# Score matmuls over 128 rows with two query tiles a batch in place of a third stack, and experts 6 and 7 loaded last

## What was changed

Each batch parity now has two query tiles of 128 partitions, qs[0] and qs[1], and one key tile. In qs[hp] only the half of head hp of a pair holds queries; the other half is zero, so that every score matmul contracts all 128 rows. There are two such sets in place of three stacks; qs[1] lies where the third stack lay and reaches over the same region of experts 6 and 7. Stack 2 is written once the transposed scores of batch 0 are done, and stack 3 once those of batch 1 are. Experts 6 and 7 load after the last transposed score.

```diff
@@ -108,8 +108,9 @@
         whi = sb("whi", [P, 4, KC, D], F32R)
         wlo = sb("wlo", [P, 4, KC, D], F32R)
         stack_at = top[0]
-        qs = [sb(f"qs{i}", [P, NG, L], F32R) for i in range(2)] + [at("qs2", [P, NG, L], F32R, late_w01)]
-        ks = [sb(f"ks{i}", [P, NG, L], F32R) for i in range(2)] + [at("ks2", [P, NG, L], F32R, late_w01 + 8192)]
+        qs = [[sb(f"qs0{i}", [P, NG, L], F32R) for i in range(2)],
+              [at(f"qs1{i}", [P, NG, L], F32R, late_w01 + 8192 * i) for i in range(2)]]
+        ks = [sb(f"ks{i}", [P, NG, L], F32R) for i in range(2)]
         va = sb("va", [P, 3, QT, HEADS, 32], F32)
         hhi = sb("hhi", [P, KC, L], F32R)
         hlo = sb("hlo", [P, KC, L], F32R)
@@ -310,24 +311,25 @@
 
         def stack_rows(engine, b, hp):
 
-            if b >= 3:
-                engine.wait_ge(t_ps, NG * (b - 2))
-                for row in range(3, 3 + 2 * RS, RS):
-                    engine.dma_start(qs[b % 3][HR * hp + row:HR * hp + row + 1, :, :].bitcast(F32),
-                                     qs[b % 3][HR * hp + row + 2 * RS:HR * hp + row + 2 * RS + 1, :, :].bitcast(F32)
-                                     ).then_inc(stack_in[hp][b % 2], 16)
+            to_q, to_k = qs[hp][b % 2], ks[b % 2]
+            if b >= 2:
+                engine.wait_ge(t_ps, NG * (b - 1))
+                for row in range(RS - 1, 3 * RS - 1, RS):
+                    r, zero = HR * hp + row, HR * (1 - hp) + row
+                    engine.dma_start(to_q[r:r + 1, :, :].bitcast(F32),
+                                     to_q[zero:zero + 1, :, :].bitcast(F32)).then_inc(stack_in[hp][b % 2], 16)
             else:
                 engine.wait_ge(qs_zero_ok, 1 + b)
                 engine.wait_ge(ks_ones_ok, 1 + b)
-            for dst, kind, row in ((qs, 0, 0), (qs, 0, 1), (qs, 1, 2), (ks, 2, 0), (ks, 2, 2), (ks, 3, 1)):
+            for dst, kind, row in ((to_q, 0, 0), (to_q, 0, 1), (to_q, 1, 2), (to_k, 2, 0), (to_k, 2, 2), (to_k, 3, 1)):
                 engine.wait_ge((qhi_ok, qlo_ok, khi_ok, klo_ok)[kind], b + 1)
                 r = HR * hp + row
-                engine.dma_start(dst[b % 3][r:r + HR - RS + 1:RS, :, :].bitcast(F32),
+                engine.dma_start(dst[r:r + HR - RS + 1:RS, :, :].bitcast(F32),
                                  qk[:, kind, hp, :].bitcast(F32)).then_inc(stack_in[hp][b % 2], 16)
 
         def stacked(b):
 
-            return 96 * (b // 2 + 1) + (32 if b == 3 else 0)
+            return 96 * (b // 2 + 1) + (32 if b >= 2 else 0)
 
         def qk_columns(w, i, m):
 
@@ -383,7 +385,7 @@
                     sp.wait_ge(ready, b + 1)
                     for hp in range(2):
                         r = HR * hp + RS - 1 + RS * i
-                        sp.dma_start(qs[b % 3][r:r + 1, :, :].bitcast(F32),
+                        sp.dma_start(qs[hp][b % 2][r:r + 1, :, :].bitcast(F32),
                                      mneg[NG * hp:NG * hp + NG, i, :].bitcast(F32)).then_inc(m_in[p], 16)
 
             def experts(first, n):
@@ -393,7 +395,6 @@
 
             stack(0)
             stack(1)
-            stack(2)
             maxima(0)
 
             sp.wait_ge(pad_ok, 2)
@@ -411,14 +412,16 @@
             for i in range(4):
                 sp.dma_start(gates[:, i], mod_d[i].partition_broadcast(P)).then_inc(gates_in, 16)
             for b in range(B):
-                if b == 1:
-                    stack(3)
-                if b == B - 1:
-                    sp.wait_ge(t_ps, NG * (B - 1))
-                experts(2 * b, 2)
+                if b < B - 1:
+                    experts(2 * b, 2)
+                if b + 2 < B:
+                    stack(b + 2)
                 if b + 1 < B:
                     maxima(b + 1)
 
+
+            sp.wait_ge(t_ps, NG * B)
+            experts(NE - 2, 2)
 
             def load_wex(half):
                 if half == 0:
@@ -494,7 +497,8 @@
                                     pattern=[[-1, P]], channel_multiplier=1).then_inc(ident_ok, 1)
             def zero_qs(i):
 
-                nc.gpsimd.memset(qs[i][:].bitcast(F32), 0.0).then_inc(qs_zero_ok, 1)
+                nc.gpsimd.memset(qs[0][i][:].bitcast(F32), 0.0)
+                nc.gpsimd.memset(qs[1][i][:].bitcast(F32), 0.0).then_inc(qs_zero_ok, 1)
 
             def rsqrt(ln, b):
 
@@ -513,7 +517,6 @@
             rsqrt(0, 1)
             pool.wait_ge(h1n_ok, 2)
             zero_qs(1)
-            zero_qs(2)
 
 
             for t, pattern, base, mult in ((iota8[:], [[1, NE]], 0, 0), (region[:], [[B * L, NE]], 0, 0),
@@ -543,7 +545,7 @@
                     last = nc.gpsimd.tensor_tensor(xs[:, QT * b + t, :], xs[:, QT * b + t, :], gbo[:], ALU.add)
                     link(last)
                 pool.sem_inc(xb_ok, 1)
-            stack(3)
+            stack(2)
 
             def keep_h2(b):
                 pool.wait_ge(h2_ok, b + 1)
@@ -563,6 +565,8 @@
             for b in range(B - 1):
                 rsqrt(1, b)
                 keep_h2(b)
+                if b == 0:
+                    stack(3)
                 route(b)
 
 
@@ -711,7 +715,6 @@
                 nc.scalar.activation(mrow[32 * n:32 * n + B, :], ps_s[0][32 * n:32 * n + B].rearrange("p a b -> p (a b)"),
                                      ACT.Copy).then_inc(mrow23_ok, 1)
             split_weights(3)
-            fill_ks(2)
             keep_qk(1)
             modulate(2)
             keep_qk(2)
@@ -1257,11 +1260,10 @@
                     pe.wait_ge(stack_in[1][p], stacked(b))
                 if 16 * b + u >= 2:
                     pe.wait_ge(mx_ok, 16 * b + u - 1)
-                r = HR * hp
                 for i in range(2):
                     g = 2 * gg + i
-                    last = nc.tensor.matmul(ps_s[hp][:, i, :], qs[b % 3][r:r + HR, g, P * qt:P * qt + P],
-                                            ks[b % 3][r:r + HR, g, :], start=True, stop=True)
+                    last = nc.tensor.matmul(ps_s[hp][:, i, :], qs[hp][p][:, g, P * qt:P * qt + P], ks[p][:, g, :],
+                                            start=True, stop=True)
                 last.then_inc(s_ps, 1)
 
             def maxima(b):
@@ -1283,11 +1285,9 @@
                 if u >= 2:
                     pe.wait_ge(exp_ok, u - 1)
                 for hp in range(2):
-                    r = HR * hp
                     for kc in range(QT):
-                        last = nc.tensor.matmul(ps_t[g % 2][:, hp, L * kc:L * kc + L],
-                                                ks[b % 3][r:r + HR, g, P * kc:P * kc + P],
-                                                qs[b % 3][r:r + HR, g, :], start=True, stop=True)
+                        last = nc.tensor.matmul(ps_t[g % 2][:, hp, L * kc:L * kc + L], ks[p][:, g, P * kc:P * kc + P],
+                                                qs[hp][p][:, g, :], start=True, stop=True)
                 last.then_inc(t_ps, 1)
 
             def weighted(b, n):
```

## What the kernel has to compute

```python
mod = (silu(c) @ wmod).reshape(4, 6, 1, -1)
sa, ca, ga, sb, cb, gb = (mod[:, i] for i in range(6))
# ga and gb keep their sign and are at least 0.25 in size
h = layernorm(x) * (1 + ca) + sa
q, k, v = (h @ W + b for W, b in ((Wq, bq), (Wk, bk), (Wv, bv)))   # 16 heads of 16
a = softmax(einsum('blhd,bLhd->bhlL', q, k) / 16)
x = x + ga * (einsum('bhlL,bLhd->blhd', a, v) @ Wo + bo)
h = layernorm(x) * (1 + cb) + sb
top2 = top_k(h @ gate, 2)                   # softmax over the two chosen
y = sum(weight[e] * ((silu(h @ w0[e]) * (h @ w1[e])) @ wo[e]) for e in top2)
out = x + gb * y
```

## Baseline

| what | value |
|---|---|
| median of 3 runs | 332.0 us (331.19 to 334.04) |
| the profiled execution's own time | 328.6 us |
| its span in the trace | 326.8 us |
| mean granted TensorE clock over the span | 0.851 |
| TensorE busy | 247.4 us (76%) |
| VectorE busy | 216.2 us (66%) |
| ScalarE busy | 142.6 us (44%) |
| GpSimd busy | 135.9 us (42%) |
| chain that ended last, by engine | TensorE 40%, DMA 21%, VectorE 18%, issue 8%, GpSimd 5%, ScalarE 4% |

### Its profile

The page is one execution under the profiler, slowest core; times in us unless marked ns, Lnnn a source line. Parts: engine busy times, 40 slices in busy tenths (PEclk is TensorE's granted clock), DMA queues, the critical chain, the costliest instruction groups (busy, mean ns, idle before and its releaser), DMA issues.

```text
span 326.8 us, 5259 instructions
## 1 busy us (share of the span) xinstructions
PE 247.4 (76%) x1528; PEld 188.8 (58%) x1529; DVE 216.2 (66%) x473; ACT 142.6 (44%) x213; POOL 135.9 (42%) x137
## 2 busy tenths in 40 slices
PE   7682686867869796686449886999999999999200
PEld 5661564437546564354337665888887888877100
DVE  3876497654884778545667897687877777783041
ACT  6661114362434244265055844566474756652000
POOL 5296030058100401131433176657566665753321
PEclk9997595697995587989577997999999999999855
DMA  6755355792930520251718103243332324233261
GB/s 222 261 142 150 96 154 162 232 344 61 278 123 32 187 78 32 66 198 40 253 33 272 53 2 63 37 65 42 57 49 49 55 43 65 37 62 36 22 202 65
DMA packets 33845, 36.11 MB, mean 110 GB/s; under 512 B 10864, under 2 KB 26944, under 8 KB 33824
## 3 DMA queue, kind: packets, MB, share of 16 engines
q1 hardware_dynamic: 27360, 25.58, 24.9%
q0 software_dynamic: 6464, 10.28, 15.7%
HBM read 22.78 MB, written 6.60 MB: 90 GB/s over the span
## 4 chain that ended last, share of the span: by engine, by line
PE 40%; DMA 21%; DVE 18%; issue 8%; POOL 5%; ACT 4%; SPq 1%; POOLq 0%; ACTq 0%; DVEq 0%
PE ps_t L1213 14%; DMA mixture_sums<-ys,ets 14%; PE ps_s L1500 6%; PE ps_pv L1301 5%; DVE mx L882 4%; PE ps_s L1263 3%; PE ps_t L1288 3%; DMA xg<-h_rows,etg 2%; POOL routed L559 2%; PE ps_pv L1492 2%; PE ps_w L1213 1%; PE ps_w L1310 1%; DMA acc<-mixture_sums 1%; DMA w_raw<-L_attn_Wq 1%; PE ps_w L1348 1%
## 5 line engine op out<-in xcount | busy, mean ns | idle before, releaser
L587 POOL DMA_INDIRECT mixture_sums<-ys,ets x23 | 49.4, 2147 | 40.7 <-DMA mixture_sums<-ys,ets 27.7
L1135 DVE TENSOR_TENSOR elo<-w,ehi 128x1024 fp32r<-128x1024 f32 x46 | 55.8, 1220 | 8.5 <-ACT ehi L756 7.4
L882 DVE TENSOR_REDUCE mx<-ps_s 128x2 f32<-128x512 f32 x64 | 41.1, 683 | 11.9 <-PE ps_s L1263 11.9
L756 ACT ACTIVATE ehi<-w 128x1024 fp32r x46 | 46.0, 1055 | 0.8 <-issue 0.8
L1500 PE MATMUL ps_s<-wex,iT 128*128 x184 | 45.4, 391 | 0.9 <-DVE iT L1120 0.9
L664 ACT ACTIVATE probs<-ps_t 128x1024 f32<-128x1024 f32 x32 | 31.8, 1026 | 32.3 <-PE ps_t L1288 32.3
L1213 PE MATMUL ps_t<-ehi,xhi 128*128 128x512 f32 x92 | 38.7, 421 | 0.0
L1500 PEld LDWEIGHTS ps_s<-wex,iT 128*128 128x128 f32 x184 | 34.2, 195 | 5.1 <-issue 1.1
L1213 PE MATMUL ps_t<-ehi,xlo 128*128 128x512 f32 x92 | 36.7, 399 | 0.0
L1213 PE MATMUL ps_t<-elo,xhi 128*128 128x512 f32 x92 | 36.3, 395 | 0.0
L762 ACT ACTIVATE act<-ps_t 128x512 f32<-128x512 f32 x23 | 13.7, 597 | 49.3 <-PE ps_t L1213 49.3
(11 more groups left out here) (178 smaller groups left out, 443.2 us busy)
## 6 DMA issues: line engine op xcount, KB each, us to landing
w<-L_ffn_w_kernel SPq DMA_DIRECT2D x16, 512.0 KB, 7.1
wex<-L_ffn_wo_kernel SPq DMA_DIRECT2D x8, 512.0 KB, 5.4
gates<-mod_scratch SPq DMA_DIRECT2D x4, 512.0 KB, 5.7
wmod_sb<-L_wmod SPq DMA_DIRECT2D x3, 512.0 KB, 4.5
qs<-qk SPq DMA_DIRECT2D x12, 128.0 KB, 2.9
ks<-qk SPq DMA_DIRECT2D x12, 128.0 KB, 4.2
qs<-qk POOLq DMA_DIRECT2D x12, 128.0 KB, 2.9
ks<-qk POOLq DMA_DIRECT2D x12, 128.0 KB, 3.6
```

What stands on the lines that cost most here:

```text
L587: nc.gpsimd.indirect_dma_start(out=acc_d, out_offset=bass.IndirectOffsetOnAxis(ap=ets[par][:, TOK:TOK + 1], axis=0), in_=ys[par][:], in_of ...
L756: nc.scalar.activation(ehi[par][:, k, :], w01[:, bass.ds(e, 1), k, :], ACT.Copy).then_inc(ehi_ok, 1)
L882: nc.vector.reduce_max(mx[:, b % 2, qt, NG * hp + 2 * gg:NG * hp + 2 * gg + 2], ps_s[hp][:], AX.X).then_inc(mx_ok, 1)
L1135: nc.vector.tensor_tensor(elo[par][:, k, :], w01[:, bass.ds(e, 1), k, :].rearrange("p e f -> p (e f)"), ehi[par][:, k, :].bitcast(F32), AL ...
```

## Timing with the edit

Change in run time: +3.7%.

The change made the kernel slower. Its median is 343.74 us (343.32 to 345.15, 4 runs) against 331.6 us (329.88 to 334.04, 4 runs). The ratio is 1.0368, with a 95% interval of 1.0295 to 1.0441, or 12.2 us. The profiled execution took 343.78 us, with a span of 342.0 us. Its span is 15.2 us longer than the one before, while the medians lie 12.1 us apart: the profiled execution of the kernel before was 3 us faster than its median. So a difference between the two traces is good to about 3 us.

What follows compares the result with a forecast made beforehand. Attention was taken as a chain from engine to engine, TensorE most often in it, bound by when a batch's stack is ready. Terms: 6.5 + 1 + 2 - 6 = +3.5 us, giving 335.5 us, between 327 and 343 us.

Steps and rivals of the forecast that it cites:

- The direction: Whole kernel: slower, by 3.5 us; chances 0.22 faster by over 1%, 0.30 within 1%, 0.48 slower by over 1%.
- The first border: Between batches 0 and 1: late second half of stack 2 delays ScalarE's eviction some 8 us, 6.5 us on the path.
- The second border: Stack 3 waits for batch 1's transposed scores; eight issues and the landing need about 8 us, a loss of 1 us.
- Experts 6 and 7 late: After attention: loading these weights late should hide behind the routing, with no loss counted.
- Side by side no longer: Score matmuls: the two heads of a pair no longer run side by side in the array, 2 us lost.
- the clock: TensorE in attention: matmuls over the full array may keep the granted clock higher, credited with 6 us gained.
- The strongest other side: Clock stays near full through all of attention, returning some 15 us instead of 6, ending at 326.5 us; no separate chance.

## Afterwards

### Why the prediction was wrong

The prediction was 335.5 us with a range of 327 to 343; the kernel took 343.74 us. The direction was right, but the loss was 12.2 us instead of 3.5.

The main cause is the first border of batches, between batch 0 and batch 1. Stack 2 has to be written there into a buffer that has just come free, and its second half came late twice over: GpSimd issued it behind twelve additions, and expert weights filled the DMA engines beside it. With GpSimd's half issued ahead of the additions, the ratio to the kernel before fell from 1.0368 to 1.0183 (6.1 us of 331). With the weights of experts 0 to 3 held back as well until the stack had landed, it fell to 1.0043 (another 4.6 us). The stretch from batch 0's last transposed scores to batch 1's first went from 26.7 to 20.1 and then to 16.5 us, as long as before the change. So the first border cost 10.8 us of the 12.2.

Step by step:

- **The first border, predicted 6.5 us, measured 10.8 us.** This is the step that failed. The mechanism was the one described (the queue order on GpSimd, the half complete at about 86 us, ScalarE's eviction of q and k held up), and the eviction did start at 86.52 us. The size was wrong for two reasons. First, the loss was counted from the old timetable. In the traces batch 1's first transposed scores started 7.6 us later than before (92.26 against 84.63), which is near the predicted 6.5, but TensorE had reached the border 2.6 us earlier (65.54 against 68.16 us). GpSimd's half waited for the gate rows and the additions and not for TensorE, so this gain was turned into waiting, and the border grew by 10.2 us. Second, the expert load wasn't seen. SyncE used to issue stack 3 there, and that held the load of experts 2 and 3 back to 83.05 us. With stack 3 moved away the load was issued at 73.57 us, and the half landed 5.1 us after its last issue, where 3.6 had been predicted. That the half was complete at 86 us as predicted is partly luck: it started 1.8 us earlier than predicted (77.20 against 78.97) and took 1.5 us longer to land. With that load held back it landed after 2.5 us and the border was 3.2 us shorter in the trace (23.5 us), though the kernel's time, 342.94 us, can't be told from 343.74. With 64-row matmuls the same hold took the landing from 7.7 to 2.7 us and the kernel from 350.67 to 344.11 us, clear of the noise. The start at the border is itself uncertain: the kernel with that load held back does the same work up to it and reached it at 68.38 us, so the 2.6 us rest on one pair of traces. The Trainium skill, page "DMA: Bandwidth & Descriptors", section "Issuing engines are not separate DMA queues", says that DMAs started by the scalar, sync or GpSimd engine run on the same 16 DMA engines and interleave. The traces agree: GpSimd's half and SyncE's weights were under way together, at a DMA share of 1.02 (all engines busy) from 74 to 82 us in the changed kernel:

```profile
74.00:82.00 8.00, 4.77 (x30) 4.56 (x29) 0.00 (x0) 0.00 (x0) 6.43 (x12) 0.83 1.02 320
```

- **The second border, predicted 1 us, measured 3.2 us.** With stack 3 alone held back in the kernel before, until the transposed scores of batch 1 were done, the ratio was 1.0098 (1.0055 to 1.0141). The prediction allowed 8 us for eight issues and a landing, of which the 6.6 us that TensorE took to get to batch 3 anyway would hide most; in the changed kernel the half of SyncE took 10.9 us, from 110.18 to 121.07, as its key DMAs were only issued by 116.62.
- **Experts 6 and 7 late, predicted hidden, measured 2.6 us.** With these weights loaded late and nothing else changed, the ratio was 1.0078 (1.0039 to 1.0116). In that trace no wait for the weights themselves stands between 150 and 190 us. But the scatter of the routing entries landed 5.2 us after its last issue instead of 2.7, with the DMA engines 0.54 busy instead of 0.20 from 160 to 170 us, and the first gather waits for it; in the changed kernel it was 4.4 us (175.05 to 179.49). That the late loads slow the scatter is read from these traces and not shown by a run of its own.
- **Side by side no longer (+2 us) and the clock (-6 us), together -4 us; measured -3.8 us.** With nothing changed but the contraction (a kernel whose scores mix the two heads), the ratio was 0.9884 (0.9792 to 0.9976). The sum came out within this interval, 0.8 to 6.9 us, and the two terms weren't measured apart. The clock did rise, from 0.66 to 0.79 between 28 and 68 us. Part of this gain lay where the changed kernel now waits: from the last transposed scores of batch 1 to the first of batch 2 it was 11.4 us before (100.84 to 112.24), 9.1 us with 128 rows alone (98.85 to 107.98), and 14.4 us in the changed kernel (110.15 to 124.55). The price of the contraction itself: at a granted clock of 1.00, four transposed score matmuls took 0.51 us before and eight 0.74 us, so four more took 0.23 us; with 128 rows it was 0.63 and 1.10 us, so four more took 0.47 us. The Trainium skill, page "TensorEngine Tiling (Array Packing)", section "Theoretical Speedup", gives up to a factor of 2 for two tiles where a dimension is 64 or less. These rows agree, with a factor of 2.0 for each further four and 1.5 for a whole group of eight, and yet the 128-row form won here over the whole kernel. A group of four in the kernel before, and a group of eight in the changed one:

```profile
65.30 0.51 PE L1288 MATMUL ps_t<-qs,ks 64*128 64x256 f32 x4
```

```profile
156.98 1.10 PE L1289 MATMUL ps_t<-qs,ks 128*128 128x256 f32 x8
```

The terms measured one by one add up to 10.8 + 3.2 + 2.6 - 3.8 = 12.8 us, against 12.2 us measured. Each is uncertain by 1 to 3 us, so that agreement is no closer than this. How much of the first border is queue order and how much is DMA traffic depends on the order in which they are taken away, as each hides behind the other: of the 26.7 us between the transposed scores, holding experts 2 and 3 alone took away 3.2 us, issuing the half first alone 6.6 us, and the half first with experts 0 to 3 held 10.2 us. In the kernel before, with three stacks and 64 rows, holding back stack 2 alone cost only 5.4 us (1.8 to 8.9); there the load of experts 2 and 3 stayed behind stack 3, at 94.30 us, and the half landed 2.7 us after its last issue.

The strongest other side, a clock near full through all of attention that returns 15 us, didn't come: with the contraction alone changed, the clock from 28 to 155 us was 0.87, up from 0.77, and the gain was 3.8 us.

### What to carry to other kernels

When a buffer is given up, look at each queue that refills it: what stands ahead of the refill on the queue that issues it, and which large loads move forward because something that used to hold them back is gone. Count a new wait from when the work now reaches it, not from the old timetable, for a gain made earlier is lost in front of a wait whose end something else sets. And test the good half of a change alone: here the 128-row contraction by itself was worth 1.2%, while the buffers it was traded for cost four times that.

### What the runs showed of the hardware

- The granted clock of TensorE was higher in every kernel here with score matmuls of 128 rows: from 28 to 68 us it was 0.74 to 0.79 in the traces of five such kernels, and 0.54 to 0.66 in those of five with 64 rows. With the same instructions in the same order, but 128 rows in place of 64 for the scores, it was 0.79 instead of 0.66 from 28 to 68 us, a mixture of 1.2 and 2.4 GHz in both, with TensorE busy for 28.53 and 27.69 us. Busy time was nearly equal, so it doesn't set the two kernels apart. That the operands of the other half were zero in the changed kernel made no difference there: it had 0.79 too.
- The last 128 KB stack DMA from GpSimd at the first border landed 2.5 to 2.7 us after its issue in the three kernels where no expert load ran beside it, and 5.1 and 7.7 us after it in the two where a 2 MB load from SyncE did. Where this half was issued early, beside SyncE's half and the gate rows and with no expert load, its key DMAs took 4.5 us (median).
